# Grouped heads: the second norm's squares taken from z instead of from value products, units written out

## What was changed

The value products `vvps` and `cps`, their mask and VectorE's two steps behind them leave. Instead ScalarE squares the finished z of a unit in the next slot, after the query copies, and VectorE sums the squares over 16 heads (stride 128 elements) into 128 columns per tile. The final stage multiplies `dacc` by a column of ones directly, without the mask `E`. The loop over slots becomes a Python loop, so all units are written out. In `prep` the first transposes wait for one half of the values instead of both, and an `out_heads` piece comes directly after `prep`.

```diff
-            with eng.Fori(0, UNITS // TURN - 1) as it:
+            for it in range(UNITS // TURN):
                 for col in range(2, TURN + 2):
                     body(Slot(it, col))
-            for col in range(2, TURN + 2):
-                body(Slot(UNITS // TURN - 1, col))
...
                     k += ROUNDS
+                if t.closes:
+                    act.wait_ge(s["zact"], t.units(-1))
+                    act.wait_ge(s["zdve"], t.units(-1))
+                    if t.later:
+                        act.wait_ge(s["dred"], t.units(-2))
+                    a(SQ[:, :, :], zT[:, :, :, :].rearrange("p h r t -> p h (r t)"), ACT.Square).then_inc(s["sq"], 1)
                 if t.preps:
...
-                if t.mids:
-                    dve.wait_ge(s["vvps"], t.units(0))
-                    v.tensor_tensor(VV[:, :], psA[:, 0:P], w("same_row"), ALU.mult).then_inc(s["vv"], 1)
...
                     dve.wait_ge(s["zps"], t.units(0))
+                    if t.closes:
+                        dve.wait_ge(s["sq"], t.units(-1))
                     for q in (2, 3):
...
-                    dve.wait_ge(s["cps"], t.units(0))
-                    v.tensor_tensor(DD[:, :], BT[:, :], psA[:, :], ALU.mult).then_inc(s["cread"], 1)
-                    dve.wait_ge(s["cread"], t.units(0))
-                    v.tensor_reduce(dred[:, :], DD[:, :].rearrange("p (h t) -> p t h", t=PLACES), AX,
+                if t.closes:
+                    dve.wait_ge(s["sq"], t.units(-1))
+                    if t.later:
+                        dve.wait_ge(s["dacc"], t.units(-2))
+                    v.tensor_reduce(dred[:, :], SQ[:, :, :].rearrange("p h n -> p n h"), AX,
                                     ALU.add).then_inc(s["dred"], 1)
-                    dve.wait_ge(s["dred"], t.units(0))
-                    v.tensor_tensor(dacc[:, t.mid_tile, :], dacc[:, t.mid_tile, :], dred[:, :], ALU.add)
+                    dve.wait_ge(s["dred"], t.units(-1))
+                    v.tensor_tensor(dacc[:, t.out_tile, :], dacc[:, t.out_tile, :], dred[:, :], ALU.add
+                                    ).then_inc(s["dacc"], 1)
...
-                    if r == 4:
-                        pe.wait_ge(s["read"], t.rounds(k + 4))
...
-                    if t.closes:
-                        pe.wait_ge(s["cread"], t.units(-1))
...
                     prep(t, k, gg, loads)
                     k += PREP
+                    out_heads()
                 if t.mids:
-                    if t.closes:
-                        pe.wait_ge(s["cread"], t.units(-1))
-                    mm(psA[:, 0:P], VT[:, t.mid_group, t.mid_tile * P:(t.mid_tile + 1) * P],
-                       VT[:, t.mid_group, t.mid_tile * P:(t.mid_tile + 1) * P], start=True, stop=True
-                       ).then_inc(s["vvps"], 1)
...
-                        if q in (1, 2):
+                        if q == 2 or q == 1 and not t.preps:
                             out_heads()
...
-                    pe.wait_ge(s["vv"], t.units(0))
...
-                    mm(psA[:, :], VV[:, :], BT[:, :], start=True, stop=True).then_inc(s["cps"], 1)
...
-                pe.wait_ge(s["e"], i + 1)
-                ins = mm(psN[:, i:i + 1], E[:, i, :, :].rearrange("p q t -> p (q t)"), w("one"),
-                         start=True, stop=True)
+                ins = mm(psN[:, i:i + 1], dacc[:, i, :], w("one"), start=True, stop=True)
```

More of the change, by code:

```diff
@@ L2066 @@
 PRE_COLS = [("gamma", 1), ("wk", GROUPS8 * P), ("bk", GROUPS8), ("bq", GROUPS8 * GHEADS), ("aw1", GROUPS8 * LATENT), ("aw1_b", 1),
-            ("aw2", LATENT), ("aw2_b", 1), ("aw2_row", LATENT), ("parity_scaled", 2), ("parity", 2), ("same_row", P),
-            ("row", 2 * SPANS),
+            ("aw2", LATENT), ("aw2_b", 1), ("aw2_row", LATENT), ("parity_scaled", 2), ("parity", 2),
             ("one", 1), ("w1_b", FF2), ("g2", 2), ("w2", 2 * P), ("w2_b", P)]
@@ L2090, in lay_grouped @@
         "parity": (row[:, None] % 2 == np.arange(2)).astype(np.float32),
-        "row": (row[:, None] == np.arange(2 * SPANS)).astype(np.float32),
-        "same_row": (row[:, None] == row[None, :]).astype(np.float32),
         "one": np.ones((P, 1), np.float32),
@@ L2128, in grouped_attention @@
         hacc = c.sb("g_hacc", [P, TILES, FF2], outer)
-        dacc = c.sb("g_dacc", [P, TILES, PLACES], outer)
+        dacc = c.sb("g_dacc", [P, TILES, P], outer)
         bqk = c.sb("g_bqk", [P, TILES, GROUPS8 * GHEADS], outer)
@@ L2323, in heads @@
         KT, VT = sb("kT", [P, 2, ROWS // 2, 2, PLACES]), sb("vT", [P, 2, TOKENS])
-        V, VV = sb("v", [P, 2, TILES, 2, GDIM]), sb("vv", [P, P])
+        V = sb("v", [P, 2, TILES, 2, GDIM])
         QT = sb("qT", [P, GHEADS, P])
@@ L2330, in heads @@
         BT = sb("bT", [P, ROWCOLS])
-        DD = sb("dd", [P, ROWCOLS])
-        dred = sb("dred", [P, PLACES])
         zT = sb("zT", [P, GHEADS, 8, PLACES])
+        SQ = sb("sq", [P, GHEADS, P])
+        dred = sb("dred", [P, P])
         psS = c.ps("gh_psS", [P, 4, HALF], st)
@@ L2337, in heads @@
         psH = c.ps("gh_psH", [P, HALF], st)
-        names = ("kzero", "gzero", "round", "read", "aps", "aT", "sps", "max", "sub", "exp", "total", "inv", "norm", "vvps",
-                 "vv", "bps", "bT", "zps", "zact", "zdve", "cps", "cread", "dred", "hps", "h", "w1s")
+        names = ("kzero", "gzero", "round", "read", "aps", "aT", "sps", "max", "sub", "exp", "total", "inv", "norm",
+                 "bps", "bT", "zps", "zact", "zdve", "sq", "dred", "dacc", "hps", "h", "w1s")
         s = {k: c.sem("gh_" + k) for k in names}
@@ L2692, in sb @@
             return c.sb("go_" + name, shape, st)
-        E = sb("e", [P, TILES, 2 * SPANS, PLACES])
         n2, rz, ss, rh = (sb(n, [P, TILES]) for n in ("n2", "rz", "ss", "rh"))
@@ L2702, in project_out @@
         psO = c.ps("go_psO", [P, TOKENS], st)
-        names = ("e", "n2ps", "n2", "rz", "pre", "h1", "stats", "ss", "rh", "tps", "hT", "ops", "sum", "silu", "ord")
+        names = ("n2ps", "n2", "rz", "pre", "h1", "stats", "ss", "rh", "tps", "hT", "ops", "sum", "silu", "ord")
         s = {k: c.sem("go_" + k) for k in names}
@@ L2745, in _ @@
             o = Order(dve, s["ord"])
[L2746 to L2749, removed]
             dve.wait_ge(s["n2ps"], 1)
```

## The program it belongs to

```python
qk  = einsum('bsghd,blgd->bghsl', q, kc) / DQK ** 0.5
att = softmax(qk, axis=-1)
z   = einsum('bghsl,blgd->bsghd', att, vc).reshape(b, s, G * H * DV)
zn  = z / max(norm(z), 1e-12) * sqrt(G * H * DV) * wz_g1     # the second norm
h1  = silu(zn @ wz_w1 + wz_b1)
```

## The kernel as it stood

| what | value |
|---|---|
| profiled execution | 2448.27 us, span 2446.5 us |
| TensorE / VectorE / ScalarE / GpSimd busy | 88% / 53% / 37% / 17% of the span |
| softmax weights' last step `bT`, first to last of 64 units | 1239.0 to 2411.5 us |
| an ordinary unit, loop (start of `zps` 1803.99 to 1821.69) | 17.70 us |
| an ordinary written-out unit (start of `sps` 2319.05 to 2336.76) | 17.71 us |
| z copies of VectorE in the first of these units | 1806.78 to 1808.05 us |
| bias add `aT` of VectorE; `sps` on TensorE that follows | from 1811.89; from 1813.12 us |
| ScalarE idle before the first two `pT` copies there | 4.94 us |
| ScalarE Exp of 1600 columns | 1.53 us |
| TensorE idle for the copies of values in `prep` (`gh_v`, `gh_vT`) | 8.5 + 6.4 us in all |

### Its profile

One profiled execution on the slowest core, in us unless ns is written; L12 is line 12 of the kernel. 1 busy time (PEld: TensorE's weight loads), 2 busy tenths in 40 slices (PEclk: granted clock), 3 DMA queues, 4 the chain that ended last, 5 costly groups with the idle time before them and its releaser, 6 DMA issues. The chain is left out here.

```text
span 2446.5 us, 51738 instructions
## 1 busy us (share of the span) xinstructions
PE 2158.9 (88%) x21844; PEld 1455.5 (59%) x21844; DVE 1290.7 (53%) x2383; ACT 916.9 (37%) x1964; POOL 413.6 (17%) x267
## 2 busy tenths in 40 slices
PE   5728768999599999867799999999999999999997
PEld 1112326888333334535577777777777777777775
DVE  6869664444455554365345454445544455454554
ACT  0025122322255554106244444344443443444342
POOL 0020041111000000022222121121211212122111
PEclk9969888999799999879799999999999999999998
DMA  9800022221310000000300000100001000000000
GB/s 388 354 8 0 21 71 82 67 67 31 115 45 0 0 0 0 16 27 2 132 1 21 35 1 21 36 21 35 1 20 37 20 36 1 21 35 1 1 1 9
DMA packets 24704, 109.05 MB, mean 45 GB/s; under 512 B 2724, under 2 KB 11972, under 8 KB 16832
## 3 DMA queue, kind: packets, MB, share of 16 engines
q1 hardware_dynamic: 24520, 106.33, 12.1%
HBM read 88.96 MB, written 0.56 MB: 37 GB/s over the span
## 5 line engine op out<-in xcount | busy, mean ns | idle before, releaser
L2591 PE MATMUL gh_psH<-gh_w,gh_zT 128*128 128x256 f32 x2048 | 518.1, 386 | 3.2 <-DVE gh_zT L2530 2.4
L2591 PEld LDWEIGHTS gh_psH<-gh_w,gh_zT 128*128 128x128 f32 x2048 | 359.6, 190 | 88.9 <-issue 54.2
L2424 POOL TENSOR_TENSOR gh_p<-gh_p,gh_tot 128x1600 f32<-128x1600 f32 x64 | 183.3, 2865 | 953.0 <-DVE gh_tot L2522 953.0
L2478 ACT ACTIVATE gh_pT<-gh_psR 100x512 f32<-100x512 f32 x256 | 146.9, 596 | 398.8 <-PE gh_psR L2650 398.8
L2520 DVE TENSOR_REDUCE gh_tot<-gh_p 128x16 f32<-128x1600 f32 x64 | 116.5, 1820 | 291.7 <-ACT gh_p L2485 291.7
L2608 PE MATMUL gh_psR<-g_xT,gh_qkv 128*128 128x128 f32 x2048 | 247.3, 279 | 11.3 <-ACT gh_qT L2471 6.3
L2608 PEld LDWEIGHTS gh_psR<-g_xT,gh_qkv 128*128 128x128 f32 x2048 | 245.2, 193 | 16.6 <-ACT gh_qT L2471 7.0
L2471 ACT ACTIVATE gh_qT<-gh_psR 128x512 f32<-128x512 f32 x256 | 152.6, 597 | 97.0 <-PE gh_psR L2608 97.0
L2510 DVE TENSOR_REDUCE gh_top<-gh_psS 128x16 f32<-128x1600 f32 x64 | 116.8, 1824 | 118.8 <-PE gh_psS L2632 118.8
L2650 PE MATMUL gh_psR<-ident,gh_p 128*100 128x128 f32 x1024 | 146.1, 275 | 8.5 <-ACT gh_v L2460 8.5
L1544 PE MATMUL lstm_psG<-lstm_w,lstm_hT 128*32 128x512 f32 x1024 | 134.4, 596 | 1.1 <-ACT lstm_hT L1388 0.6
(11 more groups left out here) (487 smaller groups left out, 3482.7 us busy)
## 6 DMA issues: line engine op xcount, KB each, us to landing
gene_ring<-in_genes SPq DMA_DIRECT2D x39, 1120.0 KB, 12.0
gh_w<-in_g_w SPq DMA_DIRECT2D x8, 2048.0 KB, 7.8
delta_y_rolled<-delta_y SPq DMA_DIRECT2D x32, 448.0 KB
gh_qkv<-in_g_qkv SPq DMA_DIRECT2D x8, 1161.0 KB, 5.2
lstm_w<-in_lstm SPq DMA_DIRECT2D x1, 4608.0 KB, 14.5
lstm_maskB<-lstm_mask_rows SPq DMA_DIRECT2D x4, 1024.0 KB, 13.9
g_pre<-in_g_pre SPq DMA_DIRECT2D x1, 1473.0 KB, 6.3
delta_w<-in_delta SPq DMA_DIRECT2D x1, 1408.0 KB, 7.6
```

The lines of the kernel that those rows point to most:

```text
L2424: nc.gpsimd.tensor_tensor(PR[:, b, :, :, :], PR[:, b, :, :, :], tot[:, b, :, :].unsqueeze(3).broadcast_to([P, SPANS, 4, LATENT]), ALU.mult ...
L2478: rounds(t, k, SPANS, lambda r, bank: a(PT[:, r, :, :].rearrange("p a b -> p (a b)"), bank[0:LATENT, :], ACT.Copy))
L2591: ins = mm(psH[:, 0:FF2], zT[:, h, :, :].rearrange("p r t -> p (r t)"), W1[:, t.out_group, h, :], start=h == 0, stop=h == GHEADS - 1)
```

## Timing with the edit

Change in run time: -2.4%.

The changed kernel takes 2382.26 us (median of 4 runs, 2380.87 to 2384.89). Its ratio to the kernel before, timed beside it at 2441.11 us, is 0.9758, with a 95% interval of 0.9739 to 0.9777: 58.9 us less.

The account below looks back on a forecast made before the run. TensorE was taken to set the pace of the heads stage. Savings of 41 (products), 12 (loop), 11 (preparation) and 2 us (final stage) sum to 66, less 5 for added work: 2382 us, range 2364 to 2408.

Parts of the forecast that it names:

- The products: Heads stage: without the value products about 0.65 us per unit leaves TensorE's path, 41 us in 64 units.
- The loop: Heads stage: written out units avoid late queries at loop turns, some 4 us each, 12 us at three turns.
- The preparation: Finer waits and output pieces moved forward hide about 11 of 15 us that TensorE waits for ScalarE's value copies.
- The added Square and sum: In units, Square (1.9 us) and sum (2.3 to 3.7) fit or cost up to 0.2 us per unit; 5 us off.
- The rival that would have made the kernel slower: Heads units: strided reduction takes 4.8 us, scores' bias comes 1.2 us late, time about 2454 us; chance of slower 0.03.
- The end: Final stage, behind the heads stage: saves about 2 us.

## Review

### Why the prediction was right

The kernel became 58.9 us faster, 2441.11 to 2382.26 us (ratio 0.9758, 0.9739 to 0.9777), where 2382 us and a gain of 62 from an older median were forecast (the terms, 66 us less 5, give 61). The main cause is that two matmul groups per unit, the value products, left TensorE, which sets the pace of the heads stage: with both put back on the changed kernel, read by nobody, an ordinary unit went from 16.99 back to 17.70 us and the kernel took 43.1 us more. The terms of the sum, one by one:

- **The products, forecast 0.65 us per unit, 41 us.** Measured 0.71 us in an ordinary unit. In the trace 0.54 us stood between the start of the second product and that of the queries, and 0.32 between the start of the first and that of the transposes. Of these 0.86 us 0.15 came back as longer groups, since their first weight loads no longer lie under a product. The forecast had allowed for it: its two gains add up to 0.64 to 0.73, and it took the low end. In the seven units that also prepare the next group's keys and values only 0.50 us goes; there TensorE now waits 0.35 us for ScalarE's copies of values that it did not wait with the products. Over the stage it is 42.7 us (1152.14 us with the products, 1109.46 without).
- **The loop, forecast 4 us at each of three turns, 12 us.** A loop of three passes turns back twice: two steps of 22.07 and 23.79 us became ordinary, which is 4.4 + 6.1 us. With the units of the kernel before written out and nothing else changed, the stage got 10.2 us shorter and ordinary units stayed at 17.70 us. Neither the way into the loop nor the way out cost anything to be seen, so counting three was wrong. The price of a turn was nearly right for the first. The second cost 1.7 us more because TensorE worked at a granted clock of 0.50 (1.2 GHz) through its queries, which took 6.40 us, not 4.37; at the first turn the clock was 1.00 (2.4 GHz). That this hid most of the wrong count was luck.
- **The preparation, forecast 11 us.** With the products in place in both, a step with a preparation went from 24.98 to 23.37 us, 1.61 us, 11.3 in seven. Putting the old order back on the changed kernel made it 1.73 us longer, with TensorE's waits for ScalarE's copies of the values at 2.33 us and not 0.55. The term was right; the two edits behind it were not tried apart.
- **The added Square and sum, forecast to fit or cost up to 0.2 us per unit, 5 us taken off.** In the units they cost nothing: without them an ordinary unit stays at 16.99 us. The Square took 1.91 us (forecast 1.9) and the sum 3.80 us (forecast 2.3 to 3.7). That the sum just fits, as forecast, held with little to spare: the bias add on VectorE ends 0.25 us ahead of the weight loads that read it, and 0.93 us ahead without the sum. The rival that would have made the kernel slower, a sum of 4.8 us with the bias 1.2 us late in every unit, failed by its size: 2048 strided elements took 3.80 us, 1.86 ns each, not the 2.34 ns that 598 ns over 256 elements gives. The two strided sums together give about 1.79 ns per element and 140 ns that do not grow (an estimate, since their strides differ, 64 and 512 bytes).
- **The end, forecast 2 us shorter.** This step failed, by a term put at nothing. The 2 us are there: without the new norm the last step and what follows it took 47.4 us, 2.1 less than before (49.4). But the drain of the new norm costs 6.7 us, so with it the stretch took 54.1 us, 4.7 more than before. In the last units there is no other work to hide a Square and a sum that follow z one slot later: 1.7 us go in the last step, where ScalarE's copies of the weights wait behind the Square and the Square behind a sum. The last sum and its accumulation stand alone for 3.8 us behind the last output product. TensorE has nothing to do for 4.60 us here; behind that its granted clock is 0.50 (1.2 GHz), and the column sums that open the final stage take 3.55 us where they take 1.92 without the norm, at 1.00 (2.4 GHz). The rest of the final stage gives 0.4 back.

Measured from the traces the terms give 42.7 + 10.5 + 11.3 - 4.7 = 59.8 us, which is what the stage and the end gave in the traces, beside 58.9 of the medians. The forecast was near to this partly by luck: the 5 us that it took off the units, which lost nothing, and the 2 us that it gave the end make -3 us, where the end alone made -4.7.

The strided sum runs at 1.86 ns per element, 3.80 us for 2048, where the contiguous one takes 1.82 us for 1600, 1.14 ns each. The Trainium skill, page "SBUF — State Buffer", section "Door 1: The DMA port swizzle", says that fp32 accesses pay when each one crosses into a new 16-byte line; the sum's stride of 512 bytes does that, and its rate agrees with a penalty, while no run here changed the stride alone (the two also differ in length, 16 elements to a sum against 100).

What the loop's turn is was seen only by its effect: at the first turn TensorE waited 2.11 us for nothing that the profile shows, then 1.41 us for ScalarE's query copies, which came late as well. The Trainium skill, page "Runtime: NRT & Kernel Launch", section "Instruction fetch mechanics", says that a taken branch to code outside the fetched window stalls until it is fetched; the two turns of 4.4 and 6.1 us, which vanish when the units are written out, agree with that, and no run here measured a fetch by itself. The queues that carry instructions moved 12 packets in each of the two stretches of 100 us with a turn (from 1500 and from 1800 us) and 6 to 9 in the others from 1300 to 2400 us.

### What to carry to other kernels

Where one engine is busy all through a steady stage, work moved from it to engines with idle time is worth at most what lies between the starts around it, times the passes (here 0.71 of 0.86 us, and 0.50 where the engine waits anyway); find the deadline of each engine that takes the work over (here 0.25 us were left) before counting the move as free. Count the drain apart: work that follows one step behind is hidden in the middle and stands bare at the end, here for 6.7 us. A loop's turn is read from the one long step per pass, and n passes have n - 1 of them.

### What the runs showed of the hardware

- A turn of a loop with 16 units in its body cost 4.4 us once and 6.1 us the other time, though a step inside took 17.70 us with registers in the waits as with constants. The 1.7 us between the two came with a granted clock of 0.50 behind the second turn; it was 1.00 at the first.
- After 4.60 us without a matmul at the end of the heads stage TensorE's granted clock was 0.50, and 16 matmuls took 3.55 us; with 0.78 us of idle time ahead of them it was 1.00 and they took 1.92. In the kernel before it went from 1.00 to 0.50 while they ran, behind 1.13 us of idle time, and they took 2.77.
- A sum over 16 heads at a stride of 128 fp32 elements took 3.57 to 3.85 us for 2048 elements on VectorE; the three shortest were the last of the stage (3.68, 3.67 and 3.57 us in the changed kernel). With the two products back on TensorE all took 3.57 to 3.73 us. Why was not tried.
